# A two-pass attention and FFN kernel on one core: a rebuilt prologue and a new order of the auxiliary steps

## The chip, the cores and the metric

One Trainium2 chip, one core. The metric is device time in microseconds, the median of several executions. Engines are named as in the profile: PE does matrix multiplies (PEld its weight loads), DVE, ACT and POOL work on vectors, SP issues transfers.

## The reference

The input x is 8 x 512 x 128 (batch, positions, model). Four residual layers follow one another: attention A, FFN, attention B, the same FFN.

```
x = x + attnA(layernorm(x)); x = x + ffn(layernorm(x))
x = x + attnB(layernorm(x)); x = x + ffn(layernorm(x))
attnA: q = x Wq; latent = (x Wk + x Wv) W_down; k = latent W_up_k; v = latent W_up_v
       16 heads of 8; softmax(clip(q k^T * scale) * decay(|i-j|)) v; out Wo
attnB: q = rope(x wq^T), one shared k = rope(x wk) and v; causal softmax(q k^T / sqrt 8) v; out wo^T
ffn:   xr, xk = mixes of x with the previous token's x; sigmoid(xr W_r) * (relu(xk W_k)^2 W_v)
```

## The kernel before, in words

**Jobs and units.** There are 16 jobs: jobs 0 to 7 are attention A of batches 0 to 7, jobs 8 to 15 attention B. A job is a row of units: 16 in A (four quads of heads by four key tiles), 12 in B (the key tiles above the diagonal are merged). A unit makes the scores of four heads as two pairs. Each pair goes through PE (scores, L758 to L775), DVE (`diagonal`, L864: decay or causal mask on the diagonal blocks, in PSUM; every A unit, two of three B units) and ACT (exponential, L674). Three PSUM slots hold the pairs in turn, so pair c can only be computed once the exponential of pair c-3 is done. The products with V (`products`, L797) run LAG = 2 units behind and accumulate in one PSUM bank, `o_bank`, which DVE empties twice a job by a transpose (`take_o`).

**Auxiliary steps.** Beside the attention of job n, the same units carry out the projections of job n+1 and the output projection and FFN of job n-1, for which one PSUM bank, `aux`, serves all steps in turn. `aux_steps(n)` (L88) lists them with the unit in which PE issues each, behind that unit's scores and products: pre_xt (transposes of the normalised input), q, k, v, q_swapped (rope), norms (row sums for a bound), wo, post_xt, ffn_k, ffn_r, ffn_v. A step claims the bank once the step before has been read out of it (`aux_emptied`).

**Who does what around a step.** Every engine's program is an order written by hand, and each engine waits in its order. DVE: `job_a` and `job_b` (L1014, L1076) say in which unit, ahead of or between the two diagonals or behind them, it reads out a step: `fold` (decay tables), `rope_cos`, `rope_sin`, `rope_k`, `place_v`, `add_attention`, `mix` (with the scaling of the previous token), `relu`, `gate_ffn`, `read_norms`; also layer norm statistics (`ln_sums`, `ln_variance`, seven small instructions) and `ln_normalise` (four instructions of 128 columns). POOL takes the power for rstd (`root`), splits folded Q and K into two f16 parts (`round_part`, `rest_part`), makes the shared key and roped query in B, the squares, the square of relu and the last residual addition. ACT copies pre_xt and post_xt out of PSUM and does the tanh. SP moves the f16 parts into `stacks`, 16 transfers per A job, 5 per B job; a job's first scores wait for the Q and positive-side K stacks, its unit 1 in A for the others.

**Prologue and tail.** The prologue folds W_k, W_v, W_down and W_up into two weights, through `aux`, one step at a time, with small warming matmuls (`keep_warm`) between; the first scores follow a wait for all packs, for `w_v_half`, and for the Q stacks. The tail (L1162 on) finishes the FFN of the last batch on otherwise idle engines; DVE also computes there whether the squared norms stay under a bound (L1177 to L1199), which sets a flag for a general fall-back program that is not taken here.

## Time and profile before

| what | value |
|---|---|
| median of 3 runs | 630.72 us (630.26 to 630.81) |
| profiled execution, its own time | 627.48 us |
| its span, first to last instruction | 625.7 us |
| PE, DVE, ACT, POOL busy | 536.5, 459.1, 431.3, 219.9 us |
| mean granted clock of PE | 0.96 |

Busy time is the sum of the time in which an engine had an instruction in work, and its matmul ends are modelled. A line of the timeline gives start, duration, engine, line of the kernel, operation, output and input, how many like it were merged, and in brackets how long the engine had been idle and what released it. A window's line gives start and end, length, busy time and count for each engine, the granted clock, the share of the DMA engines and GB/s.

### The profile page before, as it was taken

How to read it: one execution, taken by the hardware profiler on the slowest of the kernel's cores; microseconds unless marked ns; L12 is line 12 of the kernel's file. 1: busy time of each engine (PE TensorE's matmuls, PEld its weight loads, DVE VectorE, ACT ScalarE, POOL GpSimd, SP SyncE). 2: the span in 40 equal slices, each digit the busy share in tenths (PEclk: the TensorE clock that was granted, in tenths of full speed). 3: DMA queues.
4: the chain of work that ended last, by engine and by line, in shares of the span. 5: the costliest groups of instructions: out<-in, count | busy, mean ns of one | idle time of the engine just before them, and what ended most of it. 6: DMA issues, size and time to landing. Idle time of an engine off the chain costs nothing.

```text
span 625.7 us, 11781 instructions
## 1 busy us (share of the span) xinstructions
PE 536.5 (86%) x4643; PEld 213.4 (34%) x4643; DVE 459.1 (73%) x1206; ACT 431.3 (69%) x497; POOL 219.9 (35%) x227
## 2 busy tenths in 40 slices
PE   4789899898989989898799898989989898989982
PEld 3612232232322323232233343433333343433472
DVE  3656687787878878787777868787777768785745
ACT  1099898888888889898686565756566565666820
POOL 4350423425142261421613425262614335261111
PEclk9799999999999999999899898999979798999997
DMA  8530210303012030210100101010100101010000
GB/s 260 186 110 26 94 43 12 125 1 128 9 53 83 2 135 1 77 60 1 39 1 1 39 1 40 18 39 18 39 1 22 35 18 39 18 39 18 1 18 21
DMA packets 30266, 29.27 MB, mean 47 GB/s; under 512 B 3168, under 2 KB 28928, under 8 KB 30080
## 3 DMA queue, kind: packets, MB, share of 16 engines
q1 hardware_dynamic: 30208, 28.47, 13.8%
q8 instruction: 39, 0.64, 0.5%
q14 instruction: 19, 0.16, 0.1%
HBM read 4.86 MB, written 2.10 MB: 11 GB/s over the span
## 4 chain that ended last, share of the span: by engine, by line
PE 45%; DVE 30%; ACT 10%; POOL 9%; issue 4%; DMA 1%; DVEq 0%; POOLq 0%; SPq 0%
PE o_bank L797 12%; ACT probs L674 9%; DVE scores L864 9%; PE aux_bank L713 6%; DVE post_normed L898 5%; PE scores L767 3%; PE aux_bank L728 3%; PE aux_bank L734 3%; PE aux_bank L737 3%; DVE folded L915 2%; PE scores L758 2%; PE scores L761 2%; PE aux_bank L731 2%; PE scores L774 2%; PE aux_bank L709 2%
## 5 line engine op out<-in xcount | busy, mean ns | idle before, releaser
L674 ACT ACTIVATE probs<-scores 128x1024 f32<-128x1024 f32 (+1 forms) x448 | 408.9, 969 | 158.1 <-DVE scores L864 145.1
L864 DVE TENSOR_TENSOR scores<-scores,pack_rest 128x256 f32<-128x256 f32 x384 | 158.5, 425 | 69.0 <-PE scores L761 40.5
L797 PE MATMUL o_bank<-probs,v_heads 128*32 128x512 f32 x1024 | 138.1, 612 | 0.0
L797 PE MATMUL o_bank<-probs,v_shared 128*32 128x512 f32 (+3 forms) x1024 | 95.7, 471 | 0.0
L761 PE MATMUL scores<-stack 32*128 32x256 f16 (+3 forms) x512 | 61.5, 299 | 12.8 <-ACT probs L674 12.5
L580 POOL TENSOR_TENSOR act_k<-relu_k 128x512 f32<-128x512 f32 x16 | 16.6, 1040 | 154.5 <-DVE relu_k L998 154.5
L767 PE MATMUL scores<-stack 32*128 32x384 f16 (+2 forms) x384 | 49.3, 348 | 3.9 <-ACT probs L674 3.3
L758 PE MATMUL scores<-stack 32*128 32x256 f16 (+2 forms) x384 | 39.7, 279 | 9.6 <-ACT probs L674 8.2
L548 POOL TENSOR_TENSOR parts<-folded,parts 128x512 f16<-128x512 f32 x38 | 44.0, 1159 | 3.0
L544 POOL CAST parts<-folded 128x512 f16<-128x512 f32 x38 | 24.6, 647 | 56.9 <-DVE folded L915 55.8
L898 DVE TENSOR_SCALAR post_normed<-residual,post_mean,post_rstd 128x128 f32<-128x128 f32 x64 | 36.5, 621 | 7.2 <-POOL post_rstd L566 7.2
L758 PEld LDWEIGHTS scores<-stack 32*128 32x128 f16 x384 | 13.7, 91 | 67.3 <-ACT probs L674 49.5
L761 PEld LDWEIGHTS scores<-stack 32*128 32x128 f16 x512 | 19.9, 93 | 46.6 <-ACT probs L674 36.0
L585 POOL TENSOR_TENSOR residual<-gated,residual 128x512 f32<-128x512 f32 x16 | 20.3, 1270 | 40.4 <-DVE gated L1002 40.4
L915 DVE TENSOR_TENSOR folded<-aux_bank,pack_fold 128x512 f32<-128x512 f32 x32 | 21.8, 686 | 17.3 <-PE aux_bank L713 17.3
L767 PEld LDWEIGHTS scores<-stack 32*128 32x128 f16 x384 | 14.1, 91 | 57.3 <-ACT probs L674 38.2
L898 DVE TENSOR_SCALAR pre_normed<-residual,pre_mean,pre_rstd 128x128 f32<-128x128 f32 x64 | 24.4, 434 | 11.6 <-POOL pre_rstd L566 11.6
L592 POOL TENSOR_TENSOR folded<-folded 64x512 f32<-64x512 f32 x8 | 10.1, 1264 | 62.4 <-DVE folded L937 62.4
L797 PEld LDWEIGHTS o_bank<-probs,v_shared 128*32 128x32 f32 x1024 | 24.0, 111 | 23.4 <-issue 14.6
L566 POOL TENSOR_TENSOR pre_rstd<-pre_var_eps,minus_half 128x4 f32<-128x4 f32 x16 | 16.1, 1008 | 43.7 <-DVE pre_var_eps L891 43.7
L958 DVE STREAM_TRANSPOSE o_blocks<-o_bank 128x512 f32<-128x512 f32 x32 | 22.8, 714 | 11.2 <-PE o_bank L797 11.2
L797 PEld LDWEIGHTS o_bank<-probs,v_heads 128*32 128x32 f32 x1024 | 20.2, 108 | 27.9 <-issue 22.6
(111 smaller groups left out, 767.7 us busy)
## 6 DMA issues: line engine op xcount, KB each, us to landing
stack<-parts SPq DMA_DIRECT2D x160, 128.0 KB, 2.1
out_dram<-residual SPq DMA_DIRECT2D x8, 256.0 KB, 2.3
pack_rest<-pack_rest_dram SPq DMA_DIRECT2D x1, 1806.0 KB, 7.5
pack_fold<-pack_fold_dram SPq DMA_DIRECT2D x1, 512.0 KB, 4.5
stack<-stack SPq DMA_DIRECT2D x8, 64.0 KB, 1.9
pack_first<-pack_first_dram SPq DMA_DIRECT2D x1, 272.0 KB, 2.7
residual<-x_dram SPq DMA_DIRECT2D x1, 256.0 KB, 3.1
mask<-mask_dram SPq DMA_DIRECT2D x1, 64.0 KB, 3.7
```

What stands on the lines that cost most here:

```text
L544: eng.tensor_copy(parts[v][:, 0, :], folded[v][:]).then_inc(rounded[v], 1)
L548: eng.tensor_tensor(parts[v][:, 1, :], folded[v][:], parts[v][:, 0, :], ALU.subtract)\
L674: act.activation(dst, src, ACT.Exp, scale=scale / (LIFT * LIFT)).then_inc(exp_done, 1)
L713: pe.matmul(aux[:], weight, ln["pre"]["xt"][:, 1:1 + S], start=True, stop=True).then_inc(aux_filled, 1)
L758: pe.matmul(slot[:, i * S:i * S + edge], stacks[KM][buf][rows, quad, keys], stacks[QP][buf][rows, quad, 0:edge], start=True, stop=True)
L761: last = pe.matmul(slot[:, i * S + edge:(i + 1) * S], stacks[KP][buf][rows, quad, keys], stacks[QM][buf][rows, quad, edge:S], start=True, ...
L767: last = pe.matmul(slot[:, i * S:i * S + S - kt * P], stacks[KP][buf][rows, 0, kt * P:(kt + 1) * P], stacks[QM][buf][rows, quad, kt * P:S] ...
L797: last = pe.matmul(o_bank[32 * j:32 * j + 32, q0:S], v, probs[:, g % 4, j, col:col + S - q0], start=first, stop=final and kt == 3)
L864: dve.tensor_tensor(blocks, blocks, table_ap(table, 2), op).then_inc(diag_done, 1)
L898: last = dve.tensor_scalar(t_["normed"][:, t, :], X[:, b, t, :], t_["mean"][:, t:t + 1], t_["rstd"][:, t:t + 1], ALU.subtract, ALU.mult)
L915: last = dve.tensor_tensor(folded[v][:], aux[:], table, ALU.mult)
L958: dve.transpose(o_blocks[:, half, :], o_bank[:]).then_inc(o_taken, 1)
```

## The change

The diff is cut to its core; the waits and semaphores that only follow from it are left out.

- **Step order.** `aux_steps` gets new units. In A: pre_xt 0, q 1, (q_swapped 3 in job 7), wo 4, v 5, k 7, norms 9, post_xt 10, ffn_k 12, ffn_r 14, ffn_v 15. In B: pre_xt 0, q 1, q_swapped 2, wo 3, k 4, v 6, post_xt 7, norms 8, FFN 9 to 11 (job 15: norms 1). Job 0 has its five steps in units 2, 3, 4, 7, 9, and a DVE program of its own, `first_job`. DVE reads most steps out one unit later.
- **Engines.** `ln_normalise` goes to POOL (but for batch 0 and the tail). The variance is taken by four `bn_aggr` and one addition. In jobs 1 to 7 DVE copies pre_xt (ACT does in the others), in jobs 1 to 15 DVE copies post_xt. Scaling of the previous token: POOL in jobs 1 to 6, DVE in 7, DVE and ACT in B.
- **Prologue.** Weights go through score banks, copied by ACT; K through `o_bank`, V through a score bank; K's first stack and x's first batch are issued by ACT; `keep_warm(20)` replaces the waits for packs and `keep_warm(16)`; x's batches 2 to 7 are loaded behind the first stacks.
- **End.** The bound is computed in units 8 to 11 of job 15; in the tail the square is DVE's, and gate, addition and store go in two halves.

```diff
 def aux_steps(n):
...
-    steps = [(0, "pre_xt"), (1, "q"), (2, "k")]
-    if post: steps += [(4, "wo")]
-    if nxt == "B": steps += [(5, "q_swapped")]
-    steps += [(6, "norms")]
-    if post: steps += [(8, "post_xt")]
-    steps += [(9, "v")]
-    if post: steps += [(11, "ffn_k"), (12, "ffn_r"), (14, "ffn_v")]
+    steps = [(0, "pre_xt", BOTH), *whole(1, "q")]
+    if nxt == "B": steps += [(3, "q_swapped", BOTH)]
+    return steps + [(4, "wo", BOTH), *whole(5, "v"), *whole(7, "k"), (9, "norms", BOTH),
+                    (10, "post_xt", BOTH), *whole(12, "ffn_k"), (14, "ffn_r", BOTH), (15, "ffn_v", BOTH)]
...
 # POOL, per job n
+    if n and n + 2 < JOBS: next_inputs(n)          # root, wait for pre_xt(n) on PE, ln_normalise
     if nxt == "A":
-        for v, name in ((QM, "q"), (QP, "q"), (KP, "k"), (KM, "k")): round_part; rest_part
+        split(n, QM, "q"); split(n, QP, "q")
-    elif nxt == "B": shared_key(n + 1); roped_query(n + 1)
+    elif nxt: roped_query(n + 1)
-    if n: root("post", n)
+    if n: root("post", n); ln_normalise(pool, "post", (n - 1) % B, n)
+    if nxt == "A":
+        split(n, KP, "k"); split(n, KM, "k")
+        if n: scale_previous(pool, n, 0); scale_previous(pool, n, 1)
+        square(n + 1)
+    elif nxt: shared_key(n + 1)                    # square(n + 1) ahead of act_square if n < B
     if n: act_square(n)
+    if nxt and n >= B: square(n + 1)
-    if n + 2 < JOBS: root("pre", n + 3)
     if n: add_gated(n)
...
 # DVE, job_a, ahead of / behind the unit's second diagonal
+    u0: pre_sums(2 tiles) / copy_turned("pre")    u1: pre_sums(2 tiles), ln_variance / take_o
+    u2: scale_o / fold QM or rope_cos             u3: fold QP or turn_o / turn_o or rope_sin
+    u4: / add_attention   u5: post_sums(2) / post_sums(2)   u6: ln_variance / place_v
+    u8: / fold KP or rope_k_cos   u9: fold KM or rope_k_sin / take_o   u10: read_norms / copy_turned("post")
+    u11: scale_o / mix k   u12: / mix r   u13: / relu   u15: / gate_ffn
 # DVE, job_b
+    u0: pre_sums / ln_variance   u1: / take_o, scale_o, rope_cos   u2: turn_o / rope_sin
+    u3: / add_attention   u4: post_sums / ln_variance   u5: rope_k_cos, rope_k_sin   u6: / place_v   u7: / take_o
+    u8: copy_turned("post"), scale_previous(k), mix k / read_norms   u9: / mix r, relu
+    u10: / scale_o   u11: / gate_ffn              # job 15: bound(0..3) in units 8 to 11
...
 # PE, prologue
-    pe.wait_ge(loaded["rest"], 16); pe.wait_ge(mu_ready, 3); pe.wait_ge(stacked[QM][0], 16 * TERMS)
-    keep_warm(16)
+    step(-1, "pre_xt"); keep_warm(2); step(-1, "q")
+    pe.matmul(o_bank[:], w_kk[:], xs[:, 1:1 + S], start=True, stop=True).then_inc(first_k, 1)
...
+    keep_warm(20)
...
 # DVE, tail
+    dve.tensor_tensor(act_k[:], relu_k[:], relu_k[:], ALU.mult).then_inc(k_acted, 1)
+    for half in range(2):
+        dve.scalar_tensor_tensor(gated[:, cols], gate[:, cols], 1.0, aux[:, cols], ALU.add, ALU.mult)
+        dve.tensor_tensor(xb(B - 1)[:, cols], gated[:, cols], xb(B - 1)[:, cols], ALU.add).then_inc(last_done, 1)
```

## Rows read from the trace of the kernel before

**Rows 1.** Busy time by stage: prologue, job 0, jobs 1 to 6, 7, 8 to 14, 15, tail.
```profile
core 0: us, PE busy (x) PEld busy (x) DVE busy (x) ACT busy (x) POOL busy (x), PEclk, DMA share, GB/s
0.00:31.20 31.20, 18.61 (x103) 15.42 (x103) 14.70 (x50) 1.89 (x3) 13.34 (x23) 0.89 0.69 224
31.20:63.80 32.60, 28.05 (x243) 7.16 (x246) 20.57 (x57) 30.30 (x33) 9.94 (x11) 1.00 0.19 66
63.80:288.80 225.00, 202.76 (x1738) 65.92 (x1731) 180.94 (x493) 194.89 (x211) 80.68 (x84) 1.00 0.17 57
288.80:331.20 42.40, 36.85 (x292) 11.66 (x291) 31.93 (x83) 32.43 (x35) 13.80 (x13) 0.92 0.05 15
331.20:573.80 242.60, 213.25 (x1912) 90.87 (x1910) 179.84 (x448) 150.03 (x189) 94.45 (x90) 0.94 0.08 24
573.80:597.00 23.20, 21.54 (x240) 9.26 (x236) 16.05 (x45) 20.52 (x26) 3.07 (x3) 1.00 0.05 13
597.00:625.70 28.70, 15.46 (x134) 13.14 (x130) 15.04 (x36) 1.24 (x3) 4.59 (x4) 0.89 0.08 21
```
**Rows 2.** Timeline of job 3, units 2 and 3: the K projection and what follows.
```profile
144.27 1.13 PE L713 MATMUL aux_bank<-pre_xt,w_kk 128*128 128x512 f32 x2 [0.48 <-DVE folded L915]
145.33 0.35 PE L758 MATMUL scores<-stack 32*128 32x384 f16 x4
145.53 0.69 DVE L915 TENSOR_TENSOR folded<-aux_bank,pack_fold 128x512 f32<-128x512 f32 x1 [0.98 <-PE aux_bank L713]
145.66 1.07 PE L797 MATMUL o_bank<-probs,v_heads 128*32 128x512 f32 x8
146.14 0.42 DVE L864 TENSOR_TENSOR scores<-scores,pack_rest 128x256 f32<-128x256 f32 x1
...
146.59 4.01 ACT L674 ACTIVATE probs<-scores 128x1024 f32<-128x1024 f32 x4 [0.98 <-DVE scores L864]
```
**Rows 3.** Timeline of job 10, units 2 and 3.
```profile
406.88 0.39 PE L767 MATMUL scores<-stack 32*128 32x512 f16 x4
...
407.78 0.69 DVE L937 TENSOR_TENSOR folded<-aux_bank,pack_rest 64x512 f32<-64x512 f32 x1
408.50 0.77 DVE L864 TENSOR_TENSOR scores<-scores,pack_rest 128x256 f32<-128x256 f32 x2
...
408.97 3.35 ACT L674 ACTIVATE probs<-scores 128x1024 f32<-128x1024 f32 x4 [3.12 <-DVE scores L864]
```
**Rows 4.** Timeline of the prologue's normalise, and of job 10, units 6 to 8.
```profile
27.18 1.12 DVE L898 TENSOR_SCALAR pre_normed<-residual,pre_mean,pre_rstd 128x128 f32<-128x128 f32 x4 [1.20 <-POOL pre_rstd L566]
...
417.51 2.57 DVE L898 TENSOR_SCALAR post_normed<-residual,post_mean,post_rstd 128x128 f32<-128x128 f32 x4 [0.77 <-POOL post_rstd L566]
...
420.67 0.65 PE L709 MATMUL aux_bank<-pack_first,post_normed 128*128 128x128 f32 x4 [2.10 <-DVE v_shared L952]
...
423.09 1.90 PE L797 MATMUL o_bank<-probs,v_shared 128*32 128x512 f32 x8
```
**Rows 5.** Timeline of the prologue.
```profile
3.78 6.96 SPq L494 DMA_DIRECT2D norm_sum<-norm_sum_dram  x1
...
12.67 1.29 DVE L915 TENSOR_TENSOR folded<-aux_bank,pack_fold 128x512 f32<-128x512 f32 x2 [4.16 <-PE aux_bank L713]
...
24.44 5.93 PE L803 MATMUL scores<-pack_first 128*128 128x128 f32 x32 [3.95 <-DVE w_v_half L1154]
...
31.20 1.94 ACT L674 ACTIVATE probs<-scores 128x1024 f32<-128x1024 f32 x2 [20.82 <-DVE scores L864]
```
**Rows 6.** DMA issues: count, KB each, median us to landing.
```profile
stack<-parts SPq DMA_DIRECT2D x160, 128.0 KB, 2.1
```
**Rows 7.** Groups of instructions on POOL: count, busy us, mean ns, idle before.
```profile
L544 POOL CAST parts<-folded 128x512 f16<-128x512 f32 x38 | 24.6, 647 | 56.9 <-DVE folded L915 55.8
...
L566 POOL TENSOR_TENSOR pre_rstd<-pre_var_eps,minus_half 128x4 f32<-128x4 f32 x16 | 16.1, 1008 | 43.7 <-DVE pre_var_eps L891 43.7
```
**Rows 8.** Timeline of the tail.
```profile
617.91 0.66 DVE L1002 SCALAR_TENSOR_TENSOR gated<-gate,aux_bank 128x512 f32<-128x512 f32 x1
...
619.94 0.38 SPq L535 DMA_DIRECT2D out_dram<-residual  x1
```

More of the change, by code:

```diff
@@ L119 @@
 for job in range(JOBS):
-    for _, step_name in aux_steps(job):
-        AUX_AT[job, step_name] = len(AUX_AT)
+    for _, step_name, halves in aux_steps(job):
+        if 0 in halves:
+            AUX_AT[job, step_name] = len(AUX_AT)
 for step_name in AUX_TAIL:
@@ L739, in scores @@
+                if 1 in halves:
+                    last.then_inc(aux_filled, 1)
             def scores(n, u, pair):
@@ L846, in table_ap @@
         def table_ap(name, *repeats):
+            if name == "diag_decay":
+                return bass.AP(packs["fold"], 2 * S, [[2 * S + P, P], *[[0, r] for r in repeats], [1, P]])
             return flat_ap(packs["rest"], rest_at(name), *[(0, r) for r in repeats], (1, P))
@@ L1006, in read_norms, with pre_sums, prepare_ffn @@
                 dve.reduce_max(norms[:, n:n + 1], aux[0:64, :], AX.X).then_inc(aux_emptied, 1)
-            def pre_sums(n):
+            def pre_sums(n, tiles=range(TILES)):
+                if n == 0:
+                    dve.wait_ge(x_rest, 16)
                 if n + 2 >= B:
                     dve.wait_ge(x_done, n + 3 - B)
-                ln_sums("pre", (n + 2) % B)
+                ln_sums("pre", (n + 2) % B, tiles)
+            def prepare_ffn():
+                dve.wait_ge(loaded["rest"], 16)
+                for i, mu in enumerate(("mu_r", "mu_k")):
+                    dve.tensor_scalar(mu_rest[:, i:i + 1], w[mu], -1.0, 1.0, ALU.mult, ALU.add).then_inc(mu_ready, 1)
+                dve.tensor_scalar(w_v_half[:], w["w_v"], 0.5, None, ALU.mult).then_inc(mu_ready, 1)
+                dve.wait_ge(mu_ready, 3)
@@ new lines, in first_job @@
+            def first_job():
+                for u in range(UNITS["A"]):
+                    diagonal(0, u, 0)
+                    if u == 4:
+                        fold(QP, 0, "q")
+                    if u == 5:
+                        fold(KM, 0, "k")
+                    if u == 8:
+                        read_norms(0)
+                    if u == 10:
+                        place_v(0)
+                    if u == 12:
+                        scale_o(0, 0)
+                    diagonal(0, u, 1)
+                    if u == 3:
+                        fold(QM, 0, "q")
+                    if u == 4:
+                        fold(KP, 0, "k")
+                    if u == 7:
+                        prepare_ffn()
+                    if u == 9:
+                        take_o(0, 0)
+                    if u == 11:
+                        pre_sums(0)
+                        ln_variance("pre", 3)
@@ new lines, in job_a @@
+                    if u == 10:
+                        read_norms(n)
+                    if u == 11:
+                        scale_o(n, 0)
+                    diagonal(n, u, 1)
+                    if u == 0:
+                        copy_turned(n, "pre")
+                    if u == 1:
+                        take_o(n - 1, 1)
+                    if u == 2:
+                        fold(QM, n, "q") if nxt == "A" else rope_cos(n)
+                    if u == 3:
+                        turn_o(n - 1) if nxt == "A" else rope_sin(n)
@@ L1100, in job_b @@
+                        rope_k_sin(n)
+                    if u == 8:
+                        copy_turned(n, "post")
+                        scale_previous(dve, n, 0)
+                        mix(n, 0)
+                    if final and u > 7:
+                        bound(u - 8)
                     diagonal(n, u, 1)
+                    if u == 0 and pre:
+                        ln_variance("pre", n + 3)
                     if u == 1:
                         take_o(n - 1, 1)
+                        scale_o(n - 1, 1)
@@ L1168, in _ @@
             ln_variance("post", n)
-            ln_normalise("post", B - 1, n)
-            for which in range(2):
-                mix(n, which, 0)
-                mix(n, which, 1)
-            relu(n)
-            lifted = LIFT ** 4
-            for kind, scale in ((0, SCALE_A), (1, SCALE_B)):
-                dve.memset(norm_rows[0:1, 2, :].rearrange("p (r k b) -> p r k b", k=2, b=B)[:, :, kind, :],
-                           float(scale * scale / (LIMIT * LIMIT) / lifted)).then_inc(bound_step, 1)
@@ L1201, in _ @@
+            for half in range(2):
+                cols = slice(half * 2 * P, (half + 1) * 2 * P)
+                dve.scalar_tensor_tensor(gated[:, cols], gate[:, cols], 1.0, aux[:, cols], ALU.add, ALU.mult)\
+                   .then_inc(last_gated, 1)
+                dve.wait_ge(last_gated, half + 1)
+                dve.tensor_tensor(xb(B - 1)[:, cols], gated[:, cols], xb(B - 1)[:, cols], ALU.add).then_inc(last_done, 1)
             general(dve, general_dve)
```

582 lines of the change are left out of this document (310 added, 272 removed).

## The prediction, made before the result was known

> **What bounds the kernel now.** I began with the stages [rows 1]. The eight jobs of the first attention stand between 31.2 and 331.2 us, those of the second up to 597.0; six of the first kind take 225.0, or 37.5 each, seven of the second 242.6, or 34.7 each. In none is one engine busy throughout: PE has 202.76 of 225.0 and 213.25 of 242.6, DVE 180.94 and 179.84, POOL about a third. So a stage is set by the hand-over between engines, and the timeline is the next view. [Rows 2] is one unit of a first-pass job with a long auxiliary step: the K projection holds PE from 144.27 to 145.33 (1.06), the scores of both pairs to 145.66 (0.33), the products then take 1.07. The reader is to see DVE: the fold that waited for K runs at 145.53, so the diagonal of scores that were ready about 145.75 starts at 146.14, and ACT has idled 0.98. PE cannot run ahead, since a third score slot comes free only with an exponential. [Rows 3] is the same in the second pass, worse: scores at 406.88, but DVE does two rope multiplies of 0.7 first, the diagonal comes at 408.50, and ACT idles 3.12. [Rows 4] is a second kind of stall: four normalises take 1.12 alone (27.18) and 2.57 beside POOL's squares (417.51); the transposes behind them start at 420.67 after PE idled 2.10, and the products after that take 1.90 where others take 1.07: the granted clock fell from 2.4 to 1.2 GHz after that gap. The stage means of the clock, 0.92 and 0.94 against 1.00 [rows 1], say where this repeats.
>
> **The prologue** [rows 5]. The first exponential is at 31.20, because the warming matmuls (x32 in the row, 5.93, at a low clock) follow the scaling of w_v, which waits for the large pack. The change drops that wait. It also loads x on ACT's queue, drops two of four warm-ups ahead of Q, leaves the small weight copies to ACT, and gives K a bank of its own. The Q folds then start near 11.2 instead of 12.67 (0.5 from the shorter variance and earlier x, about 0.9 from warm-ups and copies; estimates). K's folds follow directly: Q 11.2 to 12.5, K to 13.8, remainder of K to 15.0, K's four stack DMAs on ACT's queue, the last issued near 16.6, landed 2.1 later [rows 6], 18.7; the 20 warm-ups end near 18. Scores 18.8, first exponential 19.7. Unit 1 needs the negative-side K: it is last on SP behind Q's eight, and lands near 21.8, a new wait of 1.2. So 31.2 becomes 20.9, **10.3 gained**; bounds 7.5 (K behind POOL's casts and at half clock) and 12. Queues: the rest of x now stands on SP behind the first stacks. A transfer behind x's small pieces held SP 6.96 [rows 5]; the next stack is due some 8 us after the first scores, so this is covered, and without that cover it would cost job 1 a few us at most. Job 0 keeps its five steps and the fold order that stalls it: nothing, bounds a gain of 1 and a loss of 1.5 (it now prepares the FFN constants).
>
> **First pass, jobs 1 to 6.** Removed from DVE: eight normalises (the costlier four up to 2.57), two previous-token scalings, and a third of each variance chain. Added: two copies of 0.7 (the row of a PSUM instruction, [rows 3]) that ACT did. POOL gets the normalises and scalings. Four bn_aggr are not in the trace: between nothing and 0.7; I take 0.4. A POOL normalise of 128 columns is not there either: below, a quarter of the 0.65 cast, 0.16; above, the 1.0 power [rows 7]; I take 0.4, nearer the cast, since neither operation is a power. Four are 1.6 (0.65 to 4.0). They are hidden: post's variance ends in unit 6 and its transposes are in unit 10, four units or some 8 us later.
> Each fold is now behind the unit that made it, so no fold waits for PE. I walked the sixteen units with the durations of [rows 2], each instruction at the later of its engine's being free and its operand. PE's work is 16 x 1.40, seven long steps of 1.06, and three short ones of together 1.6: 31.4, less about 1 since products hand over 0.07 before they end, 30.4. What stays is nine waits of 0.3 to 1.0, 5.5 in all: in units 1, 3, 4, 7, 9, 12 and 14 the second score pair waits for an exponential whose diagonal stood behind something on DVE (statistics, a fold, a copy), and in units 2 and 10 the products wait for the transpose that empties the output bank. Sum 35.9, **1.6 gained in each, 9.6 in six**. The K split now falls to units 9 to 11 on POOL, SP's eight K DMAs follow, landing some 5 us before they are due: hidden. The feed-forward's previous-token parts come from POOL behind that split: the mix in unit 11 is late if POOL is over 1.5 late.
> Job 7 shares this order with rope in place of folds: 36.5 for 42.4 [rows 1], **5.9 gained**.
>
> **Second pass, jobs 8 to 14.** K moves from unit 2 to 4, its rope multiplies to unit 5, which has no diagonal: the 3.12 stall becomes one near 2.5 that only ACT feels, as PE has Q-swapped and wo to do. The normalise goes to POOL, and its transposes come in unit 7, three after the variance: with 1.0 for the power and 1.6 for four, one to two us in hand. The gap of 2.10 and the low clock behind it go. What is late next: the pre transposes are copied by ACT behind two exponentials, so Q waits 0.85; the shared key on POOL ends near unit 8 and its stack lands some 3 us before the next job. The walk gives 30.3; I add 0.7 for SBUF instructions on DVE that POOL still holds up [rows 4]. 31.0 for 34.7, **25.6 gained in seven**; bounds 29.5 and 33.
>
> **Job 15 and tail.** The nine small instructions of the bound move from the tail into units 8 to 11, behind norms read in unit 1 instead of 5 and two moves on SP that now stand ahead of its store waits: 0.5 lost there, a loss of 2 at most. In the tail gated starts at 617.91 only because the bound ends there [rows 8]; its operand is there near 616.0. Gate and add go by halves on DVE, and the second store leaves near 617.6 instead of 619.94: **2.4 gained**.
>
> **Sum:** 10.3 + 9.6 + 5.9 + 25.6 - 0.5 + 2.4 = 53.3. The profiled execution took 627.5, so 574.2; the median of the runs shown is 3.2 above it, so **577** on their scale, own range 565 to 591.
>
> **Rivals.** *Contention takes the steady state's gain.* POOL is busier, and DVE is still to read SBUF beside it (variance, mixes, scalings). For it: 2.57 against 1.12 is 1.45 for one group [rows 4]. The Trainium skill's page "SBUF — State Buffer" (Who interferes with whom) says that VectorE's two-port forms, and those with two SBUF inputs, exclude GpSimd for a whole instruction; rows 4 agree, and moving the normalises does not remove the lock but turns it round. Against: most of DVE's work is out of PSUM. Two instructions a job, each held about 1 us on the path: first-pass jobs stay at 37.5, job 7 gives 3.9, the second pass goes to 33 (11.6). 10.3 + 3.9 + 11.6 - 0.5 + 2.4 = 27.7, **603**.
> *PE becomes the bound.* If half of my nine waits overlap, first-pass jobs take 33.3 and second-pass ones 29.5: 15.6 + 10.5 more, **551**. For it: PE's own sum is 30.4; against: [rows 2] show DVE late at every long step.
> *Slower: POOL becomes the bound.* Its place is the normalise loop, its price that of one POOL normalise. POOL is busy 94.45 / 7 = 13.5 in a second-pass job and 80.68 / 6 = 13.4 in a first-pass one [rows 1]; eight normalises add eight prices, and in the first pass two scalings 1.3. At 3.0 each that is 37.5 and 38.7: 7 x 2.8 + 6 x 1.2 = 27 lost, less the 12.2 of prologue, job 15 and tail, **646**. It decides from about 2.7 on. For it: the power takes 1.0 for four columns [rows 7]; against: that is no subtraction, and the cast does 512 columns in 0.65.
> *It does nothing in the steady state,* each stall only moving by a unit: then 12.2 from both ends remain, 618; no change at all would need a new stall of that size too.
>
> **How the numbers follow.** The forecast has 0.6, contention 0.2, PE-bound 0.12, POOL-bound 0.04, only the ends 0.04. The range of 555 to 603 takes in the forecast and the near parts of the two beside it. A difference of 0.2%, 1.3 us, is about what a measurement of this kernel can tell from none. Faster 0.94, same 0.02, slower 0.04.
>
> **What would show it.** Right: first exponential near 20; first-pass jobs near 36, second-pass ones near 31, without a normalise on DVE and at a granted clock near 1.00; the idle ahead of the transposes gone; gated directly behind its matmul. Wrong: four POOL normalises over 4 us, a fold or mix that waits for POOL, small DVE instructions of over 1 us, or a stack landing after its job was due.

## The result and the profile after

The changed kernel takes 564.42 us (median of 4 runs, 564.20 to 564.65), the kernel before 630.70 (4 runs, 630.26 to 630.81): a ratio of 0.895, 95% interval 0.8935 to 0.8966, 66 us faster. The profiled execution took 564.20 with a span of 562.3. So the forecast of 577 had the sign right and lay within its stated range (555 to 603), but the time fell just under the narrower 565 to 591, halfway between the forecast and the rival *PE becomes the bound* (551). Of the 12.6 that it was too cautious, 10.0 are in the stages. The rest comes from the 3.2 that the sum added because the profiled execution before lay that far under its median; the one after lies only 0.2 under.

First the same stages as in [rows 1]: prologue, job 0, job 1, jobs 2 to 6, 7, 8 to 14, 15, tail.

```profile
0.00:21.40 21.40, 13.92 (x71) 10.19 (x71) 9.55 (x33) 4.87 (x10) 11.09 (x21) 1.00 0.68 235
21.40:57.80 36.40, 30.43 (x246) 8.06 (x250) 19.49 (x55) 30.43 (x33) 17.52 (x21) 0.91 0.36 112
57.80:93.80 36.00, 33.67 (x296) 10.94 (x288) 26.32 (x70) 31.38 (x35) 22.18 (x24) 1.00 0.18 60
93.80:271.20 177.40, 167.51 (x1444) 55.21 (x1440) 132.92 (x351) 156.31 (x165) 115.57 (x121) 1.00 0.18 60
271.20:308.20 37.00, 34.06 (x294) 11.25 (x290) 27.90 (x73) 31.16 (x34) 20.54 (x22) 1.00 0.06 17
308.20:511.80 203.60, 198.77 (x1916) 89.27 (x1912) 141.20 (x370) 148.88 (x190) 141.93 (x143) 1.00 0.09 28
511.80:538.20 26.40, 23.33 (x248) 10.37 (x250) 19.74 (x48) 20.80 (x26) 6.12 (x7) 1.00 0.04 11
538.20:562.30 24.10, 12.27 (x106) 10.23 (x98) 11.13 (x28) 1.20 (x2) 4.16 (x3) 0.90 0.09 24
```

| stage | before | after | gained | forecast |
|---|---|---|---|---|
| prologue and job 0 | 63.8 | 57.8 | 6.0 | 10.3 |
| jobs 1 to 6 | 225.0 | 213.4 | 11.6 | 9.6 |
| job 7 | 42.4 | 37.0 | 5.4 | 5.9 |
| jobs 8 to 14 | 242.6 | 203.6 | 39.0 | 25.6 |
| job 15 | 23.2 | 26.4 | -3.2 | -0.5 |
| tail | 28.7 | 24.1 | 4.6 | 2.4 |

Two columns are to be read. PE is now busy 167.51 of 177.40 in jobs 2 to 6 (94%) and 198.77 of 203.60 in jobs 8 to 14 (98%), and its granted clock is 1.00 in every stage from job 1 to 15, where job 7 had 0.92 and jobs 8 to 14 had 0.94. Job 0 is the exception: 36.4 for 32.6, at 0.91.

The timeline of job 3 at its K projection, the place of [rows 2]:

```profile
144.78 1.12 PE L804 MATMUL aux_bank<-pre_xt,w_kk 128*128 128x512 f32 x2
...
146.27 0.77 DVE L962 TENSOR_TENSOR scores<-scores,pack_fold 128x256 f32<-128x256 f32 x2 [1.60 <-PE scores L854]
146.74 1.94 ACT L734 ACTIVATE probs<-scores 128x1024 f32<-128x1024 f32 x2 [0.43 <-DVE scores L962]
146.95 0.68 DVE L993 TENSOR_TENSOR folded<-aux_bank,pack_fold 128x512 f32<-128x512 f32 x1
```

The fold now stands behind both diagonals, DVE has waited 1.60 for scores rather than the scores for DVE, and ACT idles 0.43 where it idled 0.98. In the second pass, job 10, units 2, 3, 6 and 7, which answer to [rows 3] and [rows 4]:

```profile
374.76 2.84 ACT L734 ACTIVATE probs<-scores 128x1024 f32<-128x1024 f32 x3 [2.37 <-DVE scores L962]
...
379.55 3.13 POOL L512 TENSOR_SCALAR post_normed<-residual,post_moments,post_rstd 128x128 f32<-128x128 f32 x4
...
380.47 0.85 PE L892 MATMUL o_bank<-probs,v_shared 128*32 128x384 f32 x8
...
381.25 1.06 PE L808 MATMUL aux_bank<-pack_rest,pre_xt 128*128 128x8 f32 x8
...
383.30 0.66 PE L800 MATMUL aux_bank<-pack_first,post_normed 128*128 128x128 f32 x4
```

ACT's stall is 2.37 for 3.12 and costs nothing while PE has work. Four normalises take POOL 3.13, twice what I took, and still end 0.62 ahead of their transposes.

In the prologue and job 0, which answer to [rows 5], first one line of the kernel before, Q's projection:

```profile
11.24 1.31 PE L713 MATMUL aux_bank<-pre_xt,pack_first 128*128 128x512 f32 x2
```

and then the changed kernel:

```profile
10.57 2.05 PE L804 MATMUL aux_bank<-pre_xt,pack_first 128*128 128x512 f32 x2
...
12.73 0.69 DVE L1280 TENSOR_TENSOR folded<-aux_bank,pack_fold 128x512 f32<-128x512 f32 x1 [4.11 <-PE aux_bank L804]
...
14.11 7.78 SPq L505 DMA_DIRECT2D stack<-parts  x12
...
21.36 1.94 ACT L734 ACTIVATE probs<-scores 128x1024 f32<-128x1024 f32 x2 [5.05 <-DVE scores L962]
...
23.50 0.24 PE L851 MATMUL scores<-stack 32*128 32x128 f16 x4 [2.63 <-DMA stack<-parts]
...
24.40 3.77 ACT L734 ACTIVATE probs<-scores 128x1024 f32<-128x1024 f32 x4 [1.10 <-DVE scores L962]
...
26.01 1.94 PE L892 MATMUL o_bank<-probs,v_heads 128*32 128x512 f32 x8
...
33.84 1.95 ACT L734 ACTIVATE probs<-scores 128x1024 f32<-128x1024 f32 x2 [1.86 <-DVE scores L962]
```

The first exponential comes at 21.36 for 31.20. Then PE waits 2.63 for the negative-side K stack, the last of SP's twelve moves, which holds up ACT by 1.10. Behind that wait the products take 1.94 where they take 1.07 elsewhere: the granted clock is 0.50, 1.2 GHz, from 26 to 30. In job 15 the bound's small instructions stand between the diagonals:

```profile
530.70 0.68 DVE L1256 TENSOR_TENSOR norm_rows<-norm_rows 1x512 f32<-1x512 f32 x1
...
533.06 1.04 POOL L612 TENSOR_TENSOR act_k<-relu_k 128x512 f32<-128x512 f32 x1 [7.21 <-DVE relu_k L1085]
533.23 1.40 DVE L1260 SCALAR_TENSOR_TENSOR norm_rows<-norm_rows 1x512 f32<-1x512 f32 x1
...
535.46 0.81 ACT L734 ACTIVATE probs<-scores 128x768 f32<-128x768 f32 x1 [1.30 <-DVE scores L962]
```

The larger ones are 0.7 long although they work on one partition, one is 1.40 long beside POOL's square, and ACT waits 1.30 for the diagonal behind it. In the tail, [rows 8], gated now follows its matmul at once: it waited 2.37 for PE, not for DVE's own list. From the transpose that empties the output bank to gated are 16.26 us (539.47 to 555.73):

```profile
539.47 0.72 DVE L1045 STREAM_TRANSPOSE o_blocks<-o_bank 128x512 f32<-128x512 f32 x1 [0.78 <-PE o_bank L892]
...
550.80 1.10 PE L820 MATMUL aux_bank<-mix_k,pack_rest 128*128 128x512 f32 x2 [1.50 <-DVE mix_k L1080]
...
555.73 0.42 DVE L1315 SCALAR_TENSOR_TENSOR gated<-gate,aux_bank 128x256 f32<-128x256 f32 x1 [2.37 <-PE aux_bank L826]
```

And the groups on POOL that the forecast had to bound:

```profile
L512 POOL TENSOR_SCALAR post_normed<-residual,post_moments,post_rstd 128x128 f32<-128x128 f32 x60 | 46.9, 794 | 1.6
...
L519 POOL TENSOR_SCALAR part_k<-post_xt,mu_rest 128x512 f32<-128x512 f32 x6 | 9.4, 1571 | 1.3 <-DVE post_xt L1074 1.3
```

### The profile page after: what moved, and what is told of

Its sections match the earlier page's. It is cut to its first block, busy times and chain, and to the rows that moved or that the text cites. A ratio compares the mean times of both kernels' runs of the same rounds, so it can differ in the third digit from the quotient of the medians.

```text
span 562.3 us, 11727 instructions
## 1 busy us (share of the span) xinstructions
PE 514.0 (91%) x4599; PEld 205.5 (37%) x4599; DVE 388.2 (69%) x1021; ACT 425.0 (76%) x490; POOL 339.1 (60%) x357
## 4 chain that ended last, share of the span: by engine, by line
PE 61%; DVE 17%; ACT 14%; POOL 3%; issue 2%; SPq 1%; DMA 1%; DVEq 0%
PE o_bank L892 23%; ACT probs L734 13%; PE aux_bank L804 6%; PE scores L860 5%; DVE scores L962 5%; PE aux_bank L826 3%; PE aux_bank L818 3%; PE aux_bank L823 3%; PE scores L851 3%; PE aux_bank L808 3%; PE scores L854 3%; PE scores L867 2%; DVE mix_k L1080 2%; PE aux_bank L800 2%; POOL part_k L519 2%
## 5 line engine op out<-in xcount | busy, mean ns | idle before, releaser
L734 ACT ACTIVATE probs<-scores 128x1024 f32<-128x1024 f32 (+1 forms) x448 | 404.7, 968 | 102.0 <-DVE scores L962 94.9
L962 DVE TENSOR_TENSOR scores<-scores,pack_fold 128x256 f32<-128x256 f32 x256 | 104.1, 423 | 46.1 <-PE scores L854 43.0
L892 PE MATMUL o_bank<-probs,v_shared 128*32 128x512 f32 (+3 forms) x1024 | 88.6, 441 | 0.0
L962 DVE TENSOR_TENSOR scores<-scores,pack_rest 128x256 f32<-128x256 f32 x128 | 50.0, 422 | 10.4 <-PE scores L860 9.3
L851 PE MATMUL scores<-stack 32*128 32x256 f16 (+2 forms) x384 | 43.2, 280 | 10.4 <-ACT probs L734 6.9
L512 POOL TENSOR_SCALAR pre_normed<-residual,pre_moments,pre_rstd 128x128 f32<-128x128 f32 x60 | 47.6, 804 | 2.6 <-POOL pre_rstd L598 2.5
L512 POOL TENSOR_SCALAR post_normed<-residual,post_moments,post_rstd 128x128 f32<-128x128 f32 x60 | 46.9, 794 | 1.6
L598 POOL TENSOR_TENSOR post_rstd<-post_var_eps,minus_half 128x4 f32<-128x4 f32 x16 | 16.5, 1028 | 37.1 <-DVE post_var_eps L979 37.1
L1089 DVE SCALAR_TENSOR_TENSOR gated<-gate,aux_bank 128x512 f32<-128x512 f32 x15 | 10.3, 688 | 34.7 <-PE aux_bank L826 34.7
L576 POOL CAST parts<-folded 128x512 f16<-128x512 f32 x37 | 22.6, 611 | 19.3 <-DVE folded L993 18.2
L892 PEld LDWEIGHTS o_bank<-probs,v_shared 128*32 128x32 f32 x1024 | 23.5, 108 | 21.7 <-issue 12.6
```

Of the source, the lines that this page charges most:

```text
L512: last = eng.tensor_scalar(t_["normed"][:, t, :], X[:, b, t, :], t_["moments"][:, t, 0:1], t_["rstd"][:, t:t + 1], ALU.subtract, ALU.mult)
L576: eng.tensor_copy(parts[v][:, 0, :], folded[v][:]).then_inc(rounded[v], 1)
L598: pool.tensor_tensor(ln[side]["rstd"][:], ln[side]["var_eps"][:], minus_half[:], ALU.pow)\
L734: act.activation(dst, src, ACT.Exp, scale=scale / (LIFT * LIFT)).then_inc(exp_done, 1)
L851: pe.matmul(slot[:, i * S:i * S + edge], stacks[KM][buf][rows, quad, keys], stacks[QP][buf][rows, quad, 0:edge], start=True, stop=True)
L892: last = pe.matmul(o_bank[32 * j:32 * j + 32, q0:S], v, probs[:, g % 4, j, col:col + S - q0], start=first, stop=final and kt == 3)
```

## The experiments

All start from the changed kernel; each ratio is to the kernel before on the same chip. Where a job's length is given, it is read from windows between first exponentials, as above. Such a length is a firm number: in every trace of a kernel that leaves their code alone, jobs 1 to 6 take 213.4 together and jobs 8 to 14 203.6 to 203.7. The two ends are not firm: over traces with the same instructions there, the first exponential lies between 20.4 and 21.6 and the tail between 22.6 and 26.4. Two medians within some 3 us of each other therefore say little, and the stages are read instead.

**1. The normalises back on DVE,** in units where DVE has little else (7 and 14 in A, 6 and 11 in B); POOL keeps the powers.

```diff
-                ln_normalise(pool, "pre", (n + 2) % B, n + 3)
...
-                    ln_normalise(pool, "post", (n - 1) % B, n)
...
+                    if u == 6:
+                        ln_normalise(dve, "post", (n - 1) % B, n)
+                    if u == 11 and pre:
+                        pre_norm(n)
```

> The changed kernel with its step order, but every normalise of the steady state back on DVE, in units where DVE has little else; POOL keeps only the powers. Theory (PE's own work is now the bound and the order did most of it: PE is busy 167.5 of 177.4 us in jobs 2 to 6 and 198.8 of 203.6 in jobs 8 to 14): 0.5 to 1 us more in each job, 572 (568 to 577). Rival (it was the move of the normalise to POOL that paid: DVE's 2.57 us for four of them and the drop of the clock behind it come back, some 2 us a job): 590 or more, with a granted clock near 0.95 in jobs 8 to 14.

Measured: 571.52 (570.10 to 572.08), ratio 0.9068 (0.9024 to 0.9113), 7.1 above the changed kernel. Its windows of jobs 1 to 6 and of jobs 8 to 14:

```profile
56.85:270.13 213.28, 201.10 (x1736) 66.14 (x1728) 173.43 (x467) 187.60 (x200) 100.37 (x96) 1.00 0.18 60
306.92:518.13 211.21, 199.73 (x1916) 89.11 (x1912) 168.33 (x422) 148.84 (x189) 97.63 (x91) 1.00 0.09 27
```

The first pass does not notice: 213.28 against 213.4, with eight more instructions a job on DVE. In the second each job is 1.09 longer (211.21 less 203.60, by seven). The timeline of job 10 shows where:

```profile
381.85 2.57 DVE L512 TENSOR_SCALAR post_normed<-residual,post_moments,post_rstd 128x128 f32<-128x128 f32 x4
...
385.00 0.42 PEld L798 LDWEIGHTS aux_bank<-pack_first,post_normed 128*128 128x128 f32 x4 [0.97 <-DVE v_shared L1037]
```

That is the stall of [rows 4], 2.57 beside POOL and V's copy late behind it. But it costs PE 0.97, not 2.10, and no clock (1.00), presumably because the order around it has changed. So against normalises on DVE in these units the move to POOL is worth 7 us, not the 25 or more of the rival.

**2. The second pass's step order back.**

```diff
-        steps += [(0, "pre_xt", BOTH), (1, "q", BOTH), (2, "q_swapped", BOTH)]
+        steps += [(0, "pre_xt", BOTH), (1, "q", BOTH), (2, "k", BOTH)]
...
-        steps += [(4, "k", BOTH), (6, "v", BOTH)]
+        steps += [(4, "q_swapped", BOTH), (6, "v", BOTH)]
```

> The changed kernel with only the order of the steps in jobs 8 to 14 put back: q 1, k 2, wo 3, q_swapped 4, with the two rope multiplies of K in unit 2 and the shared key first on POOL. Theory (the stall of 3.12 us in unit 2 of the kernel before comes back, of which PE now covers a part): 1 to 1.5 us in each of seven jobs, 573 (570 to 577). Rival (PE's own work bounds these jobs in any order): at most 0.3 us a job, 564 to 566.5.

Measured: 572.57 (570.44 to 572.74), ratio 0.9082 (0.9037 to 0.9128). Jobs 8 to 14 take 211.55, 1.14 more each, and the timeline of job 10 has the old stall back (3.13, for 3.12 in [rows 3]):

```profile
377.20 1.02 ACT L737 ACTIVATE probs<-scores 128x1024 f32<-128x1024 f32 x1 [3.13 <-DVE scores L965]
```

The theory holds: order, even where PE is busy 98%, is worth 8 us.

**3. Read-out at once in the first pass,** without the free unit behind the two long steps.

```diff
                     if u == 2:
-                        scale_o(n - 1, 1)
+                        fold(QP, n, "q")
...
+                        take_o(n - 1, 1)
+                        fold(QM, n, "q")
...
+                    if u == 7:
+                        fold(KP, n, "k")
```

> The changed kernel, but in jobs 1 to 6 DVE reads the Q and K projections out at once (QM in unit 1 and QP in unit 2, KP in unit 7 and KM in unit 8) in place of one unit later, so the free unit behind the two long steps is undone and nothing else. Theory (a fold that waits for PE holds up the diagonal behind it, about 0.7 us at each of the two steps): 1.4 us in each of six jobs, 573 (569 to 576). Rival (the delay does not matter, PE is the bound): 564 to 566.

Measured: 567.94 (567.46 to 569.36), ratio 0.9024 (0.8980 to 0.9068). Jobs 1 to 6 take 217.89 (57.22 to 275.11), 0.75 more each: half of what I expected. The timeline at job 3's K step says why: the fold waits 1.38 for PE and holds up the diagonal, as in [rows 2], but ACT's wait grows only from 0.43 to 0.80:

```profile
147.33 0.69 DVE L993 TENSOR_TENSOR folded<-aux_bank,pack_fold 128x512 f32<-128x512 f32 x1 [1.38 <-PE aux_bank L804]
...
148.40 2.87 ACT L734 ACTIVATE probs<-scores 128x1024 f32<-128x1024 f32 x3 [0.80 <-DVE scores L962]
```

So the direction is shown, and the price is 0.37 at this step, not 0.7.

**4. The bound back in the tail,** in one piece ahead of the gate, and **5. the bound in units 5 and 6 of job 15.**

```diff
-                    if final and u > 7:
-                        bound(u - 8)
...
+            for part in range(4):
+                bound(part)
             filled(n, "ffn_v")
```

> The changed kernel with the nine small instructions of the bound back in the tail, ahead of the gate, and job 15 without them. Theory (job 15 lost 3.2 us to them, since they stand between the diagonals): job 15 near 23.6 in place of 26.4, the tail 1 to 2 us longer, 563 (561.5 to 564.5). Rival (job 15 is longer for another reason, the norms step in unit 1 or the new order): job 15 stays at 26 or more and the time rises to 565.5 or more.

```diff
-                    if final and u > 7:
-                        bound(u - 8)
+                    if final and u == 5:
+                        bound(0)
                     diagonal(n, u, 1)
+                    if final and u == 5:
+                        bound(1)
+                    if final and u == 6:
+                        bound(2)
+                        bound(3)
```

> The changed kernel with the bound still in job 15, but in units 5 and 6, where DVE has little else (two steps in unit 5, two behind the second diagonal of unit 6), in place of units 8 to 11. Theory (the 2.7 us that job 15 lost came from where the small instructions stood, not from what they are): job 15 near 24 in place of 26.4, the tail as in the changed kernel (24.1), 562 (561 to 563.5). Rival (they cost DVE the same wherever they stand): job 15 stays at 26 or more, 564 to 565.

Measured: 563.70 (562.89 to 564.79), ratio 0.8957 (0.8915 to 0.9000), and 563.29 (561.69 to 564.00), ratio 0.8937 (0.8889 to 0.8984): neither is told apart from the changed kernel by its time. In 4, job 15 takes 23.75 for 26.4 and the tail 26.39 for 24.1. In its tail the bound stands ahead of the gate:

```profile
536.83 0.72 DVE L1045 STREAM_TRANSPOSE o_blocks<-o_bank 128x512 f32<-128x512 f32 x1 [0.77 <-PE o_bank L892]
...
555.20 0.40 DVE L1315 SCALAR_TENSOR_TENSOR gated<-gate,aux_bank 128x256 f32<-128x256 f32 x1
```

From one to the other are 18.37, 2.1 more than in the changed kernel. So the bound costs 2.65 in job 15, or 2.1 ahead of the gate, and moving it from there into job 15, which the change did, brought nothing that the times show. (Of the 2.65, 1.1 comes back: without the bound the tail's transpose starts 2.42 behind the last exponential, for 1.31, since the feed-forward product of the batch before then still holds PE.) In 5, job 15 takes 24.82, less than in the changed kernel, more than without the bound. The timeline has a likely reason: in those units POOL normalises, and the two hold each other up, four normalises to 4.21 for 3.13 and a small instruction to 0.82 for 0.68:

```profile
521.82 4.21 POOL L512 TENSOR_SCALAR post_normed<-residual,post_moments,post_rstd 128x128 f32<-128x128 f32 x4
522.42 0.82 DVE L1261 TENSOR_TENSOR norm_rows<-norm_rows 1x512 f32<-1x512 f32 x1
```

Its profiled tail took 26.43 without a bound in it, at a mean clock of 0.79; experiment 9 takes that up.

**6. Warming matmuls over the wait in job 0,** 13 between units 0 and 1.

```diff
+                    if g == 0:
+                        keep_warm(13)
```

> The changed kernel with 13 more warming matmuls on PE between units 0 and 1 of job 0, over the wait for the negative-side K stacks. Theory (job 0 takes 36.4 and not 32.6 partly because PE's granted clock falls from 2.4 to 1.2 GHz behind that idle wait): the clock stays at 1.00 between 26 and 32 us, job 0 takes 34 to 35 and the time is 562.5 (561.5 to 563.5). Rival (only the wait costs, the clock is hidden behind the exponentials): job 0 stays at 36 or more, 564 to 565.5.

Measured: 564.47 (563.49 to 565.15), ratio 0.8967 (0.8922 to 0.9012): no gain, and job 0 takes 36.0, as the rival had it; but the clock did matter, as experiment 9 shows, and both readings missed why it fell. Windows of that run:

```profile
20.40:23.40 3.00, 2.95 (x26) 2.76 (x25) 0.65 (x2) 1.94 (x2) 2.90 (x5) 1.00 0.58 194
23.40:26.00 2.60, 0.93 (x17) 0.42 (x17) 1.09 (x3) 1.40 (x2) 2.35 (x3) 1.00 0.66 204
28.00:30.00 2.00, 2.00 (x19) 0.41 (x17) 0.76 (x2) 1.45 (x3) 0.00 (x0) 0.50 0.86 235
```

The wait itself is now covered, PE works 2.95 of 3.00; but behind unit 1 PE has only 0.93 us of work in 2.60, since all three score slots are full and no products are due, and the clock falls after that stretch.

**7. Half of the negative-side K stack on ACT's queue.**

```diff
             stack_terms(act, KP, 0, 1)
+            stack_terms(act, KM, 0, 0)
...
-                            stack_terms(sp, v, n, 0)
+                            if n or v != KM:
+                                stack_terms(sp, v, n, 0)
```

> The changed kernel with half of job 0's negative-side K stack issued on ACT's queue behind the positive side's, so that SP issues ten stack moves in place of twelve. Theory (the last move is late because SP issues twelve one after the other at 0.65 us): it lands 1 to 1.3 us earlier, job 0 35.2, 563.3 (562.5 to 564). Rival (the moves are held by the transfers themselves, some 340 GB/s in this stretch, whichever queue issues them): the last lands at 23 or later, no change, 564 to 565.

Measured: 561.75 (561.27 to 564.00), ratio 0.8932 (0.8883 to 0.8982), 2.7 below the changed kernel by the medians, but with an interval that takes in the changed kernel's 0.895. Unit 1's scores start 1.2 earlier than at 23.50, as the theory had it:

```profile
22.28 0.30 PE L853 MATMUL scores<-stack 32*128 32x128 f16 x4 [2.31 <-DMA stack<-parts]
```

In experiment 4's trace, whose first scores came at the same time (19.52, here 19.58), unit 1's came at 23.37. Job 0 takes 35.6 (20.5 to 56.1), with a clock of 0.50 between 23.4 and 28.0. That is 0.8 of the 2.7; in this trace the first exponential was also 0.9 earlier and the tail 1.1 shorter, and the edit does not touch the tail.

**8. The mask off PE,** in three of the four masked units of jobs 8 to 15.

```diff
-                        pe.matmul(slot[:, i * S:i * S + P], mask[:, 0, :], mask[:, 1, :], start=False, stop=False)
...
+                if not first and u % 3 == 2:
+                    blocks = flat_ap(psum, 1024 * (c % 3), (S, 2), (256, 2), (1, P))
+                    repeats = (2, 2)
                 dve.wait_ge(scores_done, c + 1)
```

> The changed kernel, but in jobs 8 to 15 the causal mask of units 2, 5 and 11 is added by DVE (one 128x512 instruction a pair) in place of PE's four mask matmuls a pair; unit 8 keeps them. It takes some 0.6 us of PE from each of three units of a job and gives DVE some 4.1 us a job. Theory (PE is what jobs 8 to 14 are made of, busy 198.8 of 203.6): 1.2 to 1.8 us less in each of seven jobs, 554 (551 to 557). Rival (hand-overs on DVE set the time, and PE only looks busy because its ends are modelled): no gain, 564 or more.

Measured: 565.84 and 568.69, and 575.10 and 575.86 with a mean clock of 0.95 where the first two have 0.97: slower than the changed kernel in every run, and unsteady. The trace is of the fastest. In it jobs 9 and 11 took 28.46 for 29.11, jobs 8 and 10 29.30, jobs 12 and 13 30.72, and the clock fell to 0.50 once in each of 8, 10, 12 and 13 and in none of 9, 11 and 14. A window of job 12:

```profile
440.00:444.00 4.00, 4.00 (x30) 1.87 (x29) 3.34 (x4) 2.65 (x5) 3.35 (x3) 0.50 0.02 4
```

In the 4 us from 432 DVE is busy 3.95 and PE no longer full (3.69); from 440 on the clock is 0.50. So PE is the engine the second pass is made of, but with 1.8 us less for it to do a job at full clock gains 0.65, not 1.2 to 1.8, and the idle time on PE can cost the clock. That DVE and POOL are the next bound is argued from their busy time, not shown.

**9. The clock in job 0, the bound in idle places, and all together.** Run e10 adds six warming matmuls behind unit 1's scores to the 13. Run e11 puts the bound where DVE waits in the tail. Run e12 has both (nine and six) and experiment 7's edit.

```diff
+                    if g == 1:
+                        claim(AUX_AT[0, "pre_xt"])
+                        keep_warm(6, aux)
...
             turn_o(n - 1)
+            bound(0)
             add_attention(n)
             post_sums(n)
             ln_variance("post", n)
+            bound(0.5)
             ln_normalise(dve, "post", B - 1, n)
+            bound(1)
+            bound(2)
```

> The changed kernel with 13 warming matmuls between units 0 and 1 of job 0 and six more behind unit 1's scores (into the auxiliary bank, free at that time). In the run with the first 13 alone the clock still fell near 27 us, behind a stretch in which PE had 0.93 us of work in 2.6. Theory (the idle stretch behind unit 1, not the wait ahead of it, lets the clock fall): the granted clock stays at 1.00 through 26 to 32 us, the products of units 2 and 3 take 1.06 us and not 1.4 to 1.9, job 0 34.0 to 35.0, time 562.5 to 563.5. Rival (the clock falls in spite of it, or job 0 is set by DVE's folds anyway): job 0 stays at 35.8 or more, 564 to 565.5.

> The changed kernel with the bound in the tail, but spread over the places where DVE waits there: behind the transpose of o, behind the variance, behind the normalise, and behind the square. Theory (it costs 2.7 us in job 15 and 2.0 in one piece ahead of the gate, and nothing where DVE waits): job 15 near 23.75, the tail as in the changed kernel (24.1 at the full clock), 561.8 (560.5 to 563). Rival (each place delays the chain by its own part): tail 26 or more, 564.

> What the experiments point to, together: the negative-side K stack split over two queues, nine and six warming matmuls in units 0 and 1 of job 0, and the bound in the idle places of the tail. Theory (the three add up: about 1.2, 1 to 1.5 and 2.5 us): 559.5 (557.5 to 561.5), that is faster than the changed kernel by 0.5 to 1.2%. Rival (they meet the same stall, the first two above all): 562 or more.

Measured: e10 561.43 (560.76 to 562.15), ratio 0.8918 (0.8896 to 0.8939). That is less than expected, but job 0 alone, 35.2 for 36.4, gives only 1.2 of it, a little short of the theory; the first exponential was also 1.0 earlier and the tail 1.2 shorter in this trace. Its windows of the stretch in which the clock fell before:

```profile
23.40:26.00 2.60, 2.07 (x26) 1.77 (x28) 0.77 (x2) 1.17 (x2) 1.98 (x2) 1.00 0.52 161
28.00:30.00 2.00, 1.94 (x18) 0.45 (x10) 0.77 (x2) 2.00 (x4) 0.00 (x0) 1.00 0.92 255
```

With PE at work 2.07 of those 2.60 us the clock stays at 1.00. Job 0 takes 35.2 although ACT waited 2.52 for unit 1, for 1.10 in the changed kernel's trace. e11: 563.04 (561.25 to 564.84), ratio 0.8930 (0.8903 to 0.8957): job 15 is 23.7 as expected, but the profiled tail 27.5, as the rival had it. e12: 561.10 (559.67 to 561.97), ratio 0.8905 (0.8884 to 0.8926): job 0 is 33.5 and job 15 23.8, the parts add up there, but the profiled tail is 26.3 and job 7 0.9 longer. It is the clock that lengthens these tails, not the bound: from the output bank's transpose to gated are 18.56 in e11 and 18.61 in e12, and 18.62 in experiment 5's trace, which has no bound in its tail and the same slow products; the changed kernel has 16.26. The timeline of e12 has both places, first job 7, then the tail:

```profile
295.25 1.96 PE L822 MATMUL aux_bank<-mix_k,pack_rest 128*128 128x512 f32 x2 [1.24 <-DVE mix_k L1087]
...
546.92 2.05 PE L822 MATMUL aux_bank<-mix_k,pack_rest 128*128 128x512 f32 x2 [0.79 <-DVE mix_k L1087]
```

The changed kernel's timeline has the same instruction of job 7 behind the same wait:

```profile
299.02 1.10 PE L820 MATMUL aux_bank<-mix_k,pack_rest 128*128 128x512 f32 x2 [1.24 <-DVE mix_k L1080]
```

There it takes 1.10, and so does the tail's at 550.80; in experiment 3's trace it takes 1.74 behind a wait of 1.25. These stretches can go either way.

**10. All together, with PE kept at work there.** More warming matmuls ahead of the tail's transposes and first feed-forward product and in job 7, and the bound's later steps away from POOL's power, which had grown from 1.03 to 1.39 beside one of them.

```diff
-                keep_warm((6, 12, 4, 4, 0)[k])
+                keep_warm((6, 20, 10, 4, 0)[k])
...
+                        if n == B - 1:
+                            keep_warm(4, aux)
                         pe.wait_ge(mixed_k, n)
```

> The three parts together once more, with PE kept at work where the clock fell in that profile: 20 and 10 warming matmuls in place of 12 and 4 ahead of the tail's transposes and of its first feed-forward product, and four ahead of that product in job 7; the bound's later steps moved behind the normalise and the square, away from POOL's power. Theory (the three parts did add up, and the tail and job 7 gave 3 us of it back at 1.2 GHz: tail 26.3 for 23, job 7 37.9 for 36.9, both behind a short idle stretch of PE): granted clock 1.00 in the tail's products, tail 23 to 24, 557.5 (556.5 to 559). Rival (the tail is longer by the bound's own instructions, whatever the clock): tail 26 or more, 560 to 562.

Measured: 558.77 (558.60 to 559.36, 6 runs), ratio 0.8874 (0.8841 to 0.8907): below the changed kernel's interval, and all its runs lie within 0.8 us where e12's spread over 2.3 (the changed kernel's four lie within 0.5). Windows of job 0 and the tail:

```profile
20.90:54.40 33.50, 30.77 (x273) 10.31 (x276) 19.56 (x56) 30.33 (x34) 18.07 (x21) 1.00 0.40 124
532.20:557.10 24.90, 16.56 (x142) 14.26 (x141) 15.51 (x37) 1.21 (x3) 4.17 (x3) 0.91 0.08 24
```

And its timeline:

```profile
534.64 0.72 DVE L1054 STREAM_TRANSPOSE o_blocks<-o_bank 128x512 f32<-128x512 f32 x1 [0.78 <-PE o_bank L896]
...
550.90 0.42 DVE L1330 SCALAR_TENSOR_TENSOR gated<-gate,aux_bank 128x256 f32<-128x256 f32 x1 [0.45 <-PE aux_bank L830]
```

From one to the other are 16.26, as in the changed kernel, and the feed-forward product takes 1.10: the clock held, and there the bound costs nothing. The tail's 24.9 is 0.9 over what I expected, because of the 2.42 ahead of this stretch that experiment 4 showed, and the time 1.3 over 557.5.

## Why the prediction was right, and where its terms were off

**Right in kind.** The order and the normalises' move do what the text says: undoing either brings back its stall (experiments 1 and 2), the order's at its old size, the normalises' as long as before (2.57) but with a wait of PE less than half as long; and the clock is back at 1.00 in every job of the steady state. *It does nothing in the steady state* and *POOL becomes the bound* did not come: POOL's normalise took 0.79 to 0.80, inside the bounds of 0.16 to 1.0 and twice the value I took, far from the 2.7 that would decide.

**Second pass: the step "the walk gives 30.3; I add 0.7" failed, by 1.9 us a job, 13.4 of the 17.6 that the stages gained beyond the forecast.** For the first pass the prediction takes off about 1 because a product hands over 0.07 before it ends; for the second it names no such deduction. The row at 380.47 shows it: 0.85 long, the next begins 0.78 later. Twelve products and eleven steps a job make that 1.6 (an estimate from this row). The 0.7 for contention is there in the instructions and not in the sum: mix_k of a second-pass job takes 1.41 (group of jobs 8 to 14) for a mean of 0.75 of the 16 before, yet PE is idle only 4.83 of 203.60 in all. One more reading went unused: PE's 213.25 in [rows 1] was at a clock of 0.94. At 1.00 the same work takes 198.77, so 2.1 of the 5.6 gained in a job is PE's own work at full clock. The rival *PE becomes the bound* had 29.5 for this pass, nearer than mine (29.1 came), and experiment 8 limits it: with some 1.8 less work for PE a job gained 0.65.

**First pass: 35.6 for the forecast 35.9, in part by luck.** The sum had 30.4 of work on PE and 5.5 of waits in nine places. PE is busy 167.51 / 5 = 33.5 in a job, and [rows 1] already had 202.76 / 6 = 33.8 at full clock; what is left is 2.0 of waits. In job 3 PE stands idle seven times, 0.18 to 0.53 each, 1.90 in all. So the work was 3.1 too small and the waits 3.5 too large, and the two errors met. POOL's scaling, taken at 0.65, measured 1.57, and one sign that I had named for "wrong" is there: mix_k waits 0.31 for it in job 3. It costs PE 0.20. Job 7 came at 37.0 for 36.5.

**Prologue and job 0: 6.0 gained for 10.3. Two steps failed: "the Q folds then start near 11.2" and "job 0: nothing".** Q's fold started at 12.73, no earlier than the 12.67 of [rows 5]. Q's projection began 0.67 sooner than before (10.57 for 11.24), with two warm-ups fewer ahead of it, and then took 2.05 for 1.31. A pair of such matmuls takes 1.12 in job 3, so this is the length of 1.2 GHz, although the clock column says 1.00 for the prologue; "at half clock" was a bound that I named and did not take. In none of the thirteen traces with this start does that fold begin before 12.31. That the missing warm-ups made the projection slow was not tried. What hangs on the fold came as much later: the first exponential at 21.36 for 19.7, the negative-side K at 23.50 for 21.8. These are 1.7 of the 4.3 that are missing. The wait itself was priced well in this trace, 1.10 on ACT for 1.2 (2.1 in traces of the same instructions whose first exponential came near 20.5, since the stack landed no sooner). The other 2.6 is the term that I put at nothing: job 0 lost 3.8, and apart from the wait nearly all of it in stalls of ACT (0.86, 0.41 and 1.86, where the kernel before has one of 0.55) around the stretch in which PE ran at 1.2 GHz. With the clock held (e10) only one of these stalls is left, 0.61 for 1.86; with the clock held and the stack earlier (e12) job 0 takes 33.5, where 32.6 was there before.

**Job 15: "0.5 lost, a loss of 2 at most" failed.** 3.2 were lost, 2.65 of them by the bound (experiment 4). I had counted nine small instructions and not that the larger ones are 0.7 long, that they stand ahead of diagonals, and that POOL can hold one to 1.40, which is another of the signs named for "wrong".

**Tail: 4.6 gained for 2.4, for other reasons than the sum had.** Before, 2.6 passed from the last exponential to the output bank's transpose, 18.2 from there to gated, and 7.8 from gated to the end; now 1.3, 16.26 and 6.6. The 2.0 in the middle is the bound that left (2.1 in experiment 4). The 1.3 ahead of it only comes back from job 15, where the bound now holds the attention up (1.1 of it in experiment 4). The 1.2 at the end is where the halves work, but this end varies from 5.3 to 6.6 over the traces with halves. Job 15 and tail together gained 1.4 for a forecast of 1.9. That the clock held in this trace is luck: in experiment 5 it fell, and the tail was 2.3 longer.

**Contention** is what the rival said in size; it is off the path in the second pass, and on it in job 15 and in job 7, where PE waits 1.24 for a mix_k of 1.41. Rows: 1.40 for 0.68 on DVE beside POOL's square, 4.21 for 3.13 on POOL beside DVE's small instructions. The Trainium skill's page "SBUF — State Buffer" (Who interferes with whom) says that a VectorE instruction with two SBUF inputs contends with GpSimd's reads and that the one that comes second waits; both rows agree.

**Open.** Undone one at a time, the normalises' move, the second pass's order and the first pass's free unit give back 7.1, 8.1 and 3.5 of 66. The rest was not split: a stall undone alone may be partly covered by the others' repair, and the prologue's new order (9.8 by the windows), the shorter variance and the copies of pre_xt and post_xt on DVE were not tried by themselves.

## What to carry to other kernels

When a stall goes, ask what clock PE had behind it: the gain is the stall and the work behind it at half speed, and a new wait costs both in the same way. Price a moved instruction where it will stand (ahead of which diagonal, beside which POOL instruction), not by its count; nine small ones cost 2.65 us in one place, 2.1 in another, and nothing where their engine waits anyway. And once one engine is busy some 95%, an engine move that looked large may be worth nothing (first pass) while the order of its steps still counts.

## What the runs showed of the hardware

- POOL is slow where an instruction takes a scalar per partition: subtract-and-multiply of 128 columns takes 0.80 and a multiply of 512 columns 1.57, where its cast of 512 columns takes 0.61. On DVE four of the first take 1.11 (546.52 in the tail) and one of the second 0.49.
- A two-input DVE instruction on one partition and 512 columns takes 0.62 to 0.68 where nothing holds it up, about as long as one on 128 partitions (0.69, the square in the tail).
- The clock does not follow a single wait. The same 1.24 us of idle PE in job 7 was followed by a product of 1.10 in one trace and 1.96 in another; 13 warming matmuls over the whole of one wait did not hold it, six more in the next thin stretch did. The Trainium skill's page "TensorE: Matmul & The Clock Gate" (Part 1: The HAM clock gate) says that the number of matmuls at the low clock before it rises differs from run to run of one kernel; the two traces of job 7, of two kernels with the same instructions there, show such a difference for a fall.
